# Node stage of a two-layer graph kernel: the stores of each tile split into two transfers a table

**Profiler page.** The page is one execution under the profiler, slowest core; times in us unless marked ns, Lnnn a source line. Parts: engine busy times, 40 slices in busy tenths (PEclk is TensorE's granted clock), DMA queues, the critical chain, the costliest instruction groups (busy, mean ns, idle before and its releaser), DMA issues.

```text
span 2280.5 us, 34017 instructions
## 1 busy us (share of the span) xinstructions
PE 1867.5 (82%) x8275; PEld 1181.5 (52%) x8275; DVE 1568.4 (69%) x4955; ACT 1062.2 (47%) x2235; POOL 1406.9 (62%) x1422
## 2 busy tenths in 40 slices
PE   4899999969999999687878787738788777877874
PEld 3688888856666666433333333325445444554442
DVE  9977777758999999778888888814444444444443
ACT  4133333313343434267777777734444434444442
POOL 6044444454444544377777777647777777777773
PEclk7999999989999999899999999968888888888887
DMA  3011111136666666279999999942333333333331
GB/s 85 15 68 65 65 65 65 65 119 171 177 189 173 187 174 217 67 260 334 342 341 339 337 342 339 318 114 73 85 89 90 93 97 97 96 98 99 99 99 46
DMA packets 242255, 353.15 MB, mean 155 GB/s; under 512 B 109491, under 2 KB 167599, under 8 KB 242086
## 3 DMA queue, kind: packets, MB, share of 16 engines
q1 hardware_dynamic: 149686, 183.15, 25.5%
q0 software_dynamic: 65856, 141.45, 19.5%
q10 hardware_dynamic: 26672, 28.09, 3.7%
HBM read 210.72 MB, written 180.47 MB: 172 GB/s over the span
## 4 chain that ended last, share of the span: by engine, by line
PE 23%; issue 20%; DVE 19%; POOL 17%; DMA 14%; ACT 5%; DVEq 1%; POOLq 1%; SPq 0%; ACTq 0%
POOL gathered_all L491 6%; PE bank L650 5%; POOL layer_all L528 4%; DMA layer_all<-d_sorted,node_i 4%; DMA gathered_all<-in_x_dram,ends_i 4%; POOL out_dram L500 4%; PE bank L817 3%; PE bank L819 3%; POOL node_x_all L491 3%; DVE layer_all L1249 3%; DMA out_dram<-node_x_all 3%; DMA node_x_all<-x_tab,ends_i 2%; PE bank L798 2%; PE bank L579 2%; PE bank L804 2%
## 5 line engine op out<-in xcount | busy, mean ns | idle before, releaser
L528 POOL DMA_INDIRECT layer_all<-d_sorted,node_i x392 | 391.4, 998 | 125.2 <-issue 109.3
L483 POOL DMA_INDIRECT sorted<-pay_t,place_i x196 | 192.9, 984 | 250.2 <-issue 191.9
L491 POOL DMA_INDIRECT gathered_all<-in_x_dram,ends_i x196 | 207.7, 1060 | 216.0 <-DVE ends_i L1185 161.8
L780 PE MATMUL bank<-layer_all,ident 128*128 128x512 f32 x392 | 198.7, 631 | 101.1 <-DVE layer_all L1325 101.0
L1410 DVE TENSOR_TENSOR_SCAN layer_all<-same_row,layer_all,bank 128x512 f32<-128x512 f32 x96 | 122.9, 1280 | 212.8 <-PE bank L819 212.8
L977 ACT ACTIVATE node_x_all<-bank,neg,inv 128x256 f32<-128x256 f32 x392 | 224.5, 573 | 56.6 <-DVE neg L1356 55.8
L500 POOL DMA_INDIRECT out_dram<-layer_all,tail_i x196 | 195.6, 998 | 79.1 <-issue 57.0
L491 POOL DMA_INDIRECT gathered_all<-x_tab,ends_i x196 | 188.4, 961 | 89.2 <-issue 60.1
L979 ACT ACTIVATE layer_all<-bank,neg,inv 128x256 f32<-128x256 f32 x392 | 225.8, 576 | 0.0
L491 POOL DMA_INDIRECT node_x_all<-x_tab,ends_i x196 | 185.2, 945 | 59.7 <-issue 58.2
L817 PE MATMUL bank<-h_xt,w_dst 128*128 128x512 f32 x392 | 217.1, 637 | 0.0
(11 more groups left out here) (188 smaller groups left out, 3753.0 us busy)
## 6 DMA issues: line engine op xcount, KB each, us to landing
node_x_all<-in_x_dram SPq DMA_DIRECT2D x97, 512.0 KB
x_tab<-layer_all SPq DMA_DIRECT2D x97, 512.0 KB, 3.7
out_dram<-node_x_all SPq DMA_DIRECT2D x97, 512.0 KB, 4.9
edge<-sorted SPq DMA_DIRECT2D x49, 520.0 KB, 4.3
d_sorted<-layer_all ACTq DMA_DIRECT2D x49, 512.0 KB, 3.3
layer_all<-d_sorted,node_i POOLq DMA_INDIRECT x392
sorted<-pay_t,place_i POOLq DMA_INDIRECT x196, 2.4
gathered_all<-in_x_dram,ends_i POOLq DMA_INDIRECT x196
```

The source lines that it names most:

```text
L483: pool.indirect_dma_start(out=table, out_offset=bass.IndirectOffsetOnAxis(ap=place_i[:, s, g:g + 1].bitcast(U32), axis=0), in_=pay_t[:, s, ...
L491: pool.indirect_dma_start(out=to[:, g, :], out_offset=None, in_=table, in_offset=bass.IndirectOffsetOnAxis(ap=idx[g], axis=0)).then_inc(do ...
L528: pool.indirect_dma_start(out=node_d[0:rows, s, j, :], out_offset=None, in_=d_sorted, in_offset=bass.IndirectOffsetOnAxis(ap=node_i[0:rows ...
L780: pe.matmul(z[i], ident[0:rows, 0:rows], node_d[0:rows, s, 2 * i:2 * i + 2, :].rearrange("p a d -> p (a d)"), start=False, stop=True).then ...
```

**Old kernel.**

| what | us |
|---|---|
| median of three runs (lowest, highest) | 2282.22 (2279.6, 2284.67) |
| the profiled execution: its time, its span | 2282.21, 2280.5 |
| GpSimd busy in the span, of it the 392 gathers of the node stage | 1406.9, 391.4 |
| VectorE busy, TensorE busy, ScalarE busy | 1568.4, 1867.5, 1062.2 |
| from issue to landing (median): store to `x1_tab`, store to the output | 3.7, 4.9 |

**Reference program.**

```python
def _L0_gnn_ref(x, rbf, Wf1, bf1, Wf2, bf2, Wu1, bu1, Wu2, bu2, gamma, beta, ei):
    row, col = (ei[0], ei[1])
    filt = jax.nn.silu(rbf @ Wf1 + bf1) @ Wf2 + bf2
    agg = jax.ops.segment_sum(x[col] * filt, row, num_segments=x.shape[0])
    h = jax.nn.silu(agg @ Wu1 + bu1) @ Wu2 + bu2
    mean = jnp.mean(h, axis=0)
    var = jnp.mean(jnp.square(h - mean), axis=0)
    return x + gamma * (h - mean) * jax.lax.rsqrt(var + 1e-05) + beta

def _L1_gnn_ref(x, src, dst, theta_w, theta_b, phi_w, phi_b):
    e = relu((x[dst] - x[src]) @ theta_w.T + theta_b + x[src] @ phi_w.T + phi_b)
    out = jax.ops.segment_max(e, dst, num_segments=x.shape[0])
    return jnp.where(jnp.isfinite(out), out, 0.0)

x = _layernorm(x + _L0_gnn_ref(x, edge_attr_20, ..., edge_index), axis=-1)
x = _layernorm(x + _L1_gnn_ref(x, src, dst, ...), axis=-1)
```

**Change tried.** Each table's store of a tile becomes two transfers, of two rows a partition each. The first pair is issued when `nd["rows"]` tells that rows 0 and 1 are written, the second pair after rows 2 and 3. So a tile has four stores of 256 KB, 2 KB from a partition, where it had two of 512 KB, and the counts that are waited for are 64 a tile where they were 32.

```diff
             def load_nodes(t, rows=P, r=R):
                 s = t.slot(SLOTS)
-                wait(sp, nd_out[s], t.turn(SLOTS) * 32)
+                wait(sp, nd_out[s], t.turn(SLOTS) * 64)
...
             def store_nodes(t, rows=P, r=R):
                 s = t.slot(SLOTS)
-                sp.wait_ge(nd["rows"], 2 * (t.n + 1))
-                for table, norm in ((x1_tab, node_d), (out, node_x)):
-                    to = node_tiles(table)[t.n] if rows == P else table[NN * P * R:N, :].rearrange("(p r) d -> p r d", r=R)
-                    sp.dma_start(to, norm[0:rows, s, 0:r, :]).then_inc(nd_out[s], 16)
+                for i in range(2):
+                    sp.wait_ge(nd["rows"], 2 * t.n + i + 1)
+                    for table, norm in ((x1_tab, node_d), (out, node_x)):
+                        to = node_tiles(table)[t.n] if rows == P else table[NN * P * R:N, :].rearrange("(p r) d -> p r d", r=R)
+                        sp.dma_start(to[:, 2 * i:2 * i + 2, :], norm[0:rows, s, 2 * i:2 * i + 2, :]).then_inc(nd_out[s], 16)
...
             def gather_nodes(t, rows=P, r=R):
                 s = t.slot(SLOTS)
-                wait(pool, nd_out[s], 32 * t.turn(SLOTS))
+                wait(pool, nd_out[s], 64 * t.turn(SLOTS))
...
             for s in range(SLOTS):
-                pool.wait_ge(nd_out[s], 32 * ((NN + 1 + SLOTS - 1 - s) // SLOTS))
+                pool.wait_ge(nd_out[s], 64 * ((NN + 1 + SLOTS - 1 - s) // SLOTS))
```

**Forecast.** GpSimd's issuing bounds the node stage at 5.2 us a tile; extra packets lift DMA time from 5.0 to about 5.25 us, costing about 0.05 us over 98 tiles, 5 us in all: 2287 us predicted, range 2279 to 2302 us.

**After the run.** The edit hardly moved the run time (-0.22%).

The kernel became faster by 0.22%. It took 2276.74 us (median of 16 runs, 2273.09 to 2278.71) against 2280.72 us before (16 runs, 2278.92 to 2284.67), a ratio of 0.9978 with a 95% interval of 0.9971 to 0.9986. The two medians differ by 4.0 us, or 0.17%; the ratio, on which the 0.22% rests, is not their quotient but takes in all the runs (the means are 2276.40 and 2281.34 us). The profiled execution has a span of 2274.9 us, 5.6 us less than that of before.

The account below looks back on a forecast made before the run.

Parts of the forecast that it names:

- earlier stores have nothing to shorten in the loop: Node stage: stores hold GpSimd up by nothing beyond its usual gap, so starting them earlier gains nothing there.
- GpSimd's own issuing sets the pace: Node stage: GpSimd issues a gather each 1.30 us, idling 0.31 us between, put down to issue.
- the earlier start helps only the drain: Last tile: the first half of a store starting about 2 us earlier gains under 1 us.
- the cost of the packets: Node stage stores: 256 more packets a tile over 16 engines add 0.16 us of DMA time a tile.
- GpSimd's 5.2 us: Node stage: time GpSimd takes to issue the four gathers of a tile, at 1.30 us each.
- a few hundredths: Node stage stores: us a tile for two further transfers, with a completion of their own on every engine.
- The price: DMA queues: about 10 ns a packet at no bytes, from a line through 164 ns and 56 ns packets.
- a busy share of 97%: Node stage: DMA engines 96 to 97% busy at about 340 GB/s, some 5.0 of each 5.2 us.
- no store's landing adds more than the usual gap: GpSimd's waits before the change: where a store's landing ended one, 18 times, the idle was 0.3 us at most.

**Why the prediction was wrong.**

- The kernel was forecast to become 5 us slower, and it became 4 us faster (2276.74 us for 2280.72, a ratio of 0.9978). The main cause is that half of each tile's store bytes, 512 KB, starts some 1.8 us earlier. With the stores left whole and only the order of ScalarE's instructions changed, so that one table's store could be issued 1.67 us ahead of the other's, the kernel took 2276.21 us, 0.9972 of before (0.9962 to 0.9983). With the stores split and all issued at the old moment it took 2281.3 us, 1.0004 of before (0.9995 to 1.0013). So the gain comes with the earlier start and not with the split.
- The step that failed first is that earlier stores have nothing to shorten in the loop, as GpSimd's own issuing sets the pace. GpSimd does set it, at 1.30 us a gather, but not without a break. Its idle time of before was read by its mean, 0.31 us; the longest, 1.1 us, stood in the same row. Three pauses of 1.15, 0.97 and 1.07 us, where 0.30 is the rule, cost 2.3 us. With the change, and with the whole store issued early, no idle above 0.31 us is left at these places (0.39 us in a second trace of the change), and from first to last gather the stage took 517.33 and 517.13 us for 519.52. The profile names nothing that the pauses wait for. They go with the moment at which the store bytes are queued, since nothing but this moment and the order of ScalarE's writes differed in the run with whole stores. With the stores split and all issued late there were ten pauses above 0.35 us, the longest 1.51 us.
- The second is that the earlier start helps only the drain, and by under 1 us. From the last gather to the second layer's first gather were 25.58 us before and 22.84 and 24.19 us in two traces of the change, 1.4 to 2.7 us less. How much of this the earlier start brings is not shown, since with the stores split and all issued late the same stretch was 23.87 us. Clearer is the part behind the last rows. From the store that they release to the second layer's first gather it took 7.15 us before, and 5.57 and 6.18 us in the two traces of the change. With only the last six tiles split this was 5.60 us, with all tiles but these 7.18 us, with whole stores and the table's early 5.74 us, and with all split and late 6.53 us: the four traces with an early half at the end are the four shortest, by 0.35 us. That fewer bytes then stand in front of the first load of sorted edges is argued and not shown; such a load landed 2.94 us after its issue in place of 4.37 us, but 3.10 us with all split and late.
- The third is the cost of the packets, the term that made the forecast a loss: 256 more a tile at 10 ns were to add 0.16 us of DMA time a tile and carry it past GpSimd's 5.2 us, for 5 us in all. With the stores split and nothing earlier, the packets and the further transfers cost 0.9 us in all by the ratio, between 1.1 us less and 3.0 us more. Three things were off. The sum itself: 5.0 us and 0.16 us and a few hundredths are 5.2 us, level with GpSimd's pace, and 5.25 us only at the upper end of each term; no run shows the few hundredths by themselves. The price: for packets of 2 KB in place of 4 KB the shares of the two queues rose together by 1.1 points in that run and by 1.6 points in the change, 3 to 5 ns a further packet; only packets of 1 KB in place of 2 KB took 7.5 ns each in the hardware queue. And the wait: a busy share of 97% was taken to leave no room. With packets of 1 KB, 768 more a tile than before, the busy share read 1.02, the rate stayed at 339 GB/s and the kernel lost 5 us (1.0022 of before), where the reckoning at 10 ns, 0.48 us a tile on 5.0 us against 5.2 us, gives 27 us. So the share is no measure of the time that is left.
- What held: GpSimd sets the pace at 5.2 us a tile before and after, and no store's landing adds more than the usual gap (0.3 us at most) in either trace.
- What stays open: what GpSimd does in the pauses; whether the store bytes must start earlier or only be spread over two moments; and how the end's gain divides between the last gathers' landings and the last loads. The stretch from the last gather to the last rows' store varied between 16.6 and 18.4 us over all traces, with no order by the kind of store.

**What to carry to other kernels.**

Where transfers of a stage keep the DMA engines busy nearly all the time, try issuing a store as soon as its first part is ready, even if the engine that sets the pace is another: half of the bytes 1.8 us earlier was worth 0.2% here, in pauses of GpSimd and at the end of the stage. The Trainium skill, in "DMA: Bandwidth & Descriptors", section Rules for kernel authors, says to issue a DMA early, to compute, and to wait on its semaphore late, and these runs agree as to the early issue (2276.21 us with one store issued 1.67 us earlier, 2282.24 us without). Reordering the instructions that write, so that one whole tensor is ready first, gave as much as splitting the stores (2276.21 and 2277.88 us beside each other). In a row of waits, read the longest beside the mean, and don't take a busy share near 1 for a limit without a run that adds work to it.

**What the runs showed of the hardware.**

- The three long pauses of GpSimd before fall on the 114th, 210th and 306th gather of the stage, 96 apart: 1.15, 0.97 and 1.07 us. With the last six tiles alone split they fall on the same three (0.95, 0.60 and 1.07 us), and with packets of 1 KB issued late too (1.03, 1.21 and 1.02 us, among eight). With all tiles but the last six split only the 210th is left (0.89 us); with all split and late there are ten, the 210th and the 306th among them (0.91 and 1.51 us) but not the 114th. With the change these gathers have 0.31, 0.30 and 0.31 us, and 0.30, 0.39 and 0.35 us in its second trace. The stage's loop in the program repeats after six tiles, and 96 gathers are 24 tiles; what recurs there was not found. The DMA share alone does not order the traces: between 1100 and 1300 us it was 0.96 to 0.97 before, with pauses, and 0.98 with the change, without.
- The DMA share of a stretch can read above 1: 1.02 with packets of 1 KB, at 339 GB/s.
- With packets of 1 KB SyncE took 0.83 to 1.00 us to issue each of the last tile's four stores, of 84 partitions, and 0.37 to 0.50 us for those of the tile before, of 128; in the change the last two took 0.32 and 0.39 us. The stretch from there to the second layer's first gather grew to 9.08 us with it. Why the last tile's take longer was not tried.
